# Block 1 attention: seven mask rows in the operands and GpSimd triangles in place of mask matmuls on the transposed scores, with three smaller edits

## What was changed

The mask matmul of the transposed scores is left out. Seven more rows in each operand (now 108 instead of 101 on the contracted side) mask whole blocks of 32 keys; row m holds 1 for keys from 32(m+1) on, and -1e30 for queries below that. The rest of each triangle is zeroed by GpSimd after the exponential, with two `affine_select` per group of four heads, and `weighted_values` waits for these. The scatters are issued in pairs between those, sixteen pairs from the second group of sequence 2 to the first group of sequence 6, each pair after the one before it has landed. Three smaller edits go with it: the share of a slot's row is copied out of the ring, so that the load of a later slot tile no longer waits for a result; the DMA that zeroes the slots of block 1 is issued in block 0's shared expert instead of in its routed experts; and VectorE's two `low_x` of block 1 are done in sequence 7 instead of 6. The zeroing of a half of the down weights is cut in two.

```diff
-SLOPE_ROW, MAX_ROW, ALL_ROWS = 96, 99, 101
+SLOPE_ROW, MAX_ROW, BLOCK_ROW = 96, 99, 101
+KEYS = 32
+ALL_ROWS = BLOCK_ROW + SEQ // KEYS - 1
...
-                            sp.wait_ge(ey_sb, tile(1, j + 1))
...
+                for n, dst in enumerate((QS, KS)):
+                    sp.dma_start(dst[slot][BLOCK_ROW:ALL_ROWS],
+                                 block_rows_dram[n].unsqueeze(1).to_broadcast([ALL_ROWS - BLOCK_ROW, H, SEQ]))\
+                      .then_inc(qk_landed[slot], 16)
...
-            def scatter_halves(together):
-
-                pool.wait_ge(halves_low, NCH)
-                pool.wait_ge(s_zeroed1, 16)
-                for n in range(2 * NTOK):
-                    r, t = n // NTOK, n % NTOK
-                    if n % NTOK == 0:
-                        if r:
-                            pool.wait_ge(scattered[1], 16 * NTOK)
-                            pool.tensor_tensor(rows1[:, :, 0], own_places[:, NTOK:], slotf[:, NTOK:], ALU.subtract)
-                            pool.tensor_copy(rows1[:, :, 1], share[:, :, 1]).then_inc(labels_set, 1)
-                        pool.wait_ge(labels_set, r + 1)
-                    elif n % together == 0:
-                        pool.wait_ge(scattered[1], 16 * n)
-                    pool.indirect_dma_start(out=slots1_dram,
-                                            out_offset=bass.IndirectOffsetOnAxis(ap=slot_of[:, n:n + 1], axis=0),
-                                            in_=rows1[:, t, :], in_offset=None).then_inc(scattered[1], 16)
-
...
+            pool.memset(block_rows[:, 0], 0.0)
+            pool.memset(block_rows[:, 1], 1.0).then_inc(rows_set, 1)
+            pool.wait_ge(rows_set, 4)
+            for n, fill in enumerate((-1e30, 0.0)):
+                ins = pool.affine_select(block_rows[:, n], block_rows[:, n], [[1, SEQ]], ALU.is_ge, fill, base=-KEYS,
+                                         channel_multiplier=-KEYS)
+            ins.then_inc(rows_set, 1)
...
+            def keep_earlier_keys(bb, g):
+
+                pool.wait_ge(exd, after(12 * bb + 3 * g + 3))
+                first, last = exps0[:, g % 2, :, 0:P], exps1[:, g % 2]
+                pool.affine_select(first, first, [[0, 4], [1, P]], ALU.is_ge, 0.0, base=0, channel_multiplier=-1)
+                pool.affine_select(last, last, [[0, 4], [1, P]], ALU.is_ge, 0.0, base=0, channel_multiplier=-1)\
+                    .then_inc(ex_masked, 1)
+
+            def places():
+                pool.wait_ge(ex_set, once(1, 1))
+                pool.iota(own_places, [[P, 2 * NTOK]], base=-2 * NTOK * P, channel_multiplier=1,
+                          allow_small_or_imprecise_dtypes=True)
+                pool.iota(unused_places, [[P, SLOTS[1]]], base=2 * NTOK * P, channel_multiplier=1,
+                          allow_small_or_imprecise_dtypes=True).then_inc(places_set, 1)
+                pool.wait_ge(places_set, 1)
+
+            def second_labels():
+                pool.wait_ge(scattered[1], 16 * NTOK)
+                pool.tensor_tensor(rows1[:, :, 0], own_places[:, NTOK:], slotf[:, NTOK:], ALU.subtract)
+                pool.tensor_copy(rows1[:, :, 1], share[:, :, 1]).then_inc(labels_set, 1)
+
+            def scatter_halves(first, last):
+
+                if first == 0:
+                    pool.wait_ge(s_zeroed1, 16)
+                pool.wait_ge(labels_set, first // NTOK + 1)
+                if first:
+                    pool.wait_ge(scattered[1], 16 * first)
+                for n in range(first, last):
+                    pool.indirect_dma_start(out=slots1_dram,
+                                            out_offset=bass.IndirectOffsetOnAxis(ap=slot_of[:, n:n + 1], axis=0),
+                                            in_=rows1[:, n % NTOK, :], in_offset=None).then_inc(scattered[1], 16)
+
+            keep_earlier_keys(0, 0)
             reciprocal_deviation(NCH - 1)
-            for c in range(NCH):
-                low_halves(c)
-            pool.wait_ge(ex_set, once(1, 1))
-            pool.iota(own_places, [[P, 2 * NTOK]], base=-2 * NTOK * P, channel_multiplier=1,
-                      allow_small_or_imprecise_dtypes=True)
-            pool.iota(unused_places, [[P, SLOTS[1]]], base=2 * NTOK * P, channel_multiplier=1,
-                      allow_small_or_imprecise_dtypes=True).then_inc(places_set, 1)
-            pool.wait_ge(places_set, 1)
-            scatter_halves(4)
-            pool.wait_ge(st_ps, after(12 * (NSEQ - 1)))
-            pool.memset(dn1[1].bitcast(F32), 0.0).then_inc(dn_zero, 1)
-            for kind in range(2):
-                pool.wait_ge(part_stored[kind], 32 * NCH)
-            pool.memset(hs1[:, :, INNER:D], 0.0).then_inc(pads_set, 1)
+            keep_earlier_keys(0, 1)
+            low_halves(0)
+            keep_earlier_keys(0, 2)
+            low_halves(1)
+            keep_earlier_keys(0, 3)
+            keep_earlier_keys(1, 0)
+            low_halves(2)
+            keep_earlier_keys(1, 1)
+            low_halves(3)
+            keep_earlier_keys(1, 2)
+            places()
+            keep_earlier_keys(1, 3)
+            keep_earlier_keys(2, 0)
+            keep_earlier_keys(2, 1)
+            for bb in range(2, NSEQ):
+                for g in range(4):
+                    if bb > 2 or g >= 2:
+                        keep_earlier_keys(bb, g)
+                    at = 4 * (bb - 2) + g - 1
+                    if 0 <= at < NTOK:
+                        if at == NTOK // 2:
+                            second_labels()
+                        scatter_halves(2 * at, 2 * at + 2)
+                    if bb == NSEQ - 1 and g < 2:
+                        pool.memset(dn1[1].bitcast(F32)[:, g * E1 // 2:(g + 1) * E1 // 2, :], 0.0).then_inc(dn_zero, 1)
+                    if bb == NSEQ - 1 and g == 2:
+                        for kind in range(2):
+                            pool.wait_ge(part_stored[kind], 32 * NCH)
+                        pool.memset(hs1[:, :, INNER:D], 0.0).then_inc(pads_set, 1)
...
                         h = column(4 * g + 2 * (part % 2) + n)
-                        pe.matmul(bank[:, n * queries_:(n + 1) * queries_], k[:, h, kt * P:(kt + 1) * P],
-                                  q[:, h, kt * P:SEQ], start=(n == 0), stop=False, skip_group_check=True)
-                    pe.matmul(bank[:].rearrange("p (n q) -> p n q", n=heads)[:, :, 0:P], identb,
-                              mask_k.unsqueeze(1).to_broadcast([P, heads, P]), start=False, stop=True,
-                              skip_group_check=True).then_inc(st_ps, 1)
+                        mm = pe.matmul(bank[:, n * queries_:(n + 1) * queries_], k[:, h, kt * P:(kt + 1) * P],
+                                       q[:, h, kt * P:SEQ], start=(n == 0), stop=(n == heads - 1), skip_group_check=True)
+                    mm.then_inc(st_ps, 1)
 
             def weighted_values(bb, g):
 
-                pe.wait_ge(exd, after(12 * bb + 3 * g + 3))
+                pe.wait_ge(ex_masked, 4 * bb + g + 1)
...
-                        act.wait_ge(xg_landed[j % XRING], landings(1, j, XRING, SLOTS[0]))
+                        act.wait_ge(slot_labelled, j + 1)
                         act.activation(ys1[:, j % YRING, :], PS[6 + j % 2][:, 0:D], ACT.Identity,
-                                       scale=xg1[:, j % XRING, 1:2]).then_inc(ey_sb, 1)
+                                       scale=slot_share[:, j:j + 1]).then_inc(ey_sb, 1)
...
-                if n == 20:
-                    act.wait_ge(s_zrow, 1)
-                    act.dma_start(slots1_dram.rearrange("(n p) d -> p n d", p=P),
-                                  zrow[:].unsqueeze(1).to_broadcast([P, SLOTS[1], ROW])).then_inc(s_zeroed1, 16)
...
+                if k == 4:
+                    act.wait_ge(s_zrow, 1)
+                    act.dma_start(slots1_dram.rearrange("(n p) d -> p n d", p=P),
+                                  zrow[:].unsqueeze(1).to_broadcast([P, SLOTS[1], ROW])).then_inc(s_zeroed1, 16)
...
-                    dve.tensor_tensor(returns_to[:, j:j + 1], xg1[:, j % XRING, 0:1], unused_places[:, j:j + 1], ALU.add)\
-                       .then_inc(slot_labelled, 1)
+                    place, part = xg1[:, j % XRING, 0:1], xg1[:, j % XRING, 1:2]
+                    dve.tensor_tensor(returns_to[:, j:j + 1], place, unused_places[:, j:j + 1], ALU.add)
+                    dve.tensor_copy(slot_share[:, j:j + 1], part).then_inc(slot_labelled, 1)
...
-                dve.wait_ge(dn_zero, 1)
                 for n in range(0, 4, 2):
+                    dve.wait_ge(dn_zero, n // 2 + 1)
                     dve.tensor_copy(dn1[1][0:INNER - P, 4 * n:4 * n + 8, :],
                                     dn_stage[0:INNER - P, n:n + 2, :, D:2 * D]).then_inc(dn_dve, 1)
...
-                if u == NSEQ - 2:
+                if not ahead:
                     low_x(1, 0)
                     low_x(1, 1)
-                if not ahead:
                     last_down_weights()
...
```

(36 more changed lines are left out.)

## What the kernel has to compute

```python
scores = jnp.einsum('bqhd,bkhd->bhqk', q, k) * scale          # 16 heads of 16
bias = slopes[:, None, None] * rel[None, :, :]
causal = pos[None, :] <= pos[:, None]
scores = jnp.where(causal[None, None], scores + bias[None], jnp.finfo(scores.dtype).min)
attn = jax.nn.softmax(scores, axis=-1)
out = jnp.einsum('bhqk,bkhd->bqhd', attn, v).reshape(B, S, H)
...
y0 = _mlp(xf, sw1, sw2, sw3).astype(jnp.float32)
def step(y, ws):
    e1, e2, e3, we = ws
    out = _mlp(xf, e1, e2, e3).astype(jnp.float32)
    return (y + out * we[:, None], None)
```

## Baseline

| | before |
|---|---|
| median of 3 executions | 679.96 us (678.69 to 683.5) |
| the profiled execution's own time | 682.36 us |
| its span | 680.6 us |
| TensorE matmul busy | 608.7 us (89%) |
| VectorE busy | 412.2 us (61%) |
| ScalarE busy | 307.8 us (45%) |
| GpSimd busy | 182.3 us (27%) |
| mean granted TensorE clock | 0.976 of full speed |
| share of TensorE in the chain that ended last | 68% |

### Its profile

The page is one execution under the profiler, slowest core; times in us unless marked ns, Lnnn a source line. Parts: engine busy times, 40 slices in busy tenths (PEclk is TensorE's granted clock), DMA queues, the critical chain, the costliest instruction groups (busy, mean ns, idle before and its releaser), DMA issues.

```text
span 680.6 us, 12936 instructions
## 1 busy us (share of the span) xinstructions
PE 608.7 (89%) x4224; PEld 482.2 (71%) x4224; DVE 412.2 (61%) x1033; ACT 307.8 (45%) x654; POOL 182.3 (27%) x202
## 2 busy tenths in 40 slices
PE   4989998998999999999768897999898989899984
PEld 4858887998898888778545565576675667777663
DVE  6376657554454465575778566666565366667477
ACT  2223433565454443443245534345443746556542
POOL 0227540300004441400123110544402015555300
PEclk9999998999999999999987988999998999999998
DMA  9903562638923610134517404565898005545463
GB/s 318 301 31 120 163 207 76 221 115 255 316 76 88 196 47 19 54 123 102 105 63 187 85 11 149 137 151 189 183 191 180 2 25 151 154 141 151 132 203 105
DMA packets 82089, 93.99 MB, mean 138 GB/s; under 512 B 18335, under 2 KB 74610, under 8 KB 80210
## 3 DMA queue, kind: packets, MB, share of 16 engines
q1 hardware_dynamic: 68618, 68.04, 36.5%
q0 software_dynamic: 6864, 18.79, 8.6%
q10 hardware_dynamic: 6544, 6.34, 3.0%
HBM read 51.44 MB, written 41.57 MB: 137 GB/s over the span
## 4 chain that ended last, share of the span: by engine, by line
PE 68%; DVE 16%; DMA 8%; issue 4%; ACT 3%; SPq 1%; ACTq 0%; POOLq 0%; DVEq 0%; POOL 0%
PE bank L959 11%; PE bank L1048 9%; PE bank L1085 6%; PE bank L1138 4%; PE bank L791 4%; DMA xn<-slots 3%; PE bank L884 3%; PE bank L979 3%; PE bank L1062 2%; PE bank L1219 2%; PE bank L836 2%; PE bank L1201 2%; PE bank L1174 2%; DVE mneg L2152 2%; PE bank L1147 2%
## 5 line engine op out<-in xcount | busy, mean ns | idle before, releaser
L2152 DVE TENSOR_REDUCE mneg<-bank 128x2 f32<-128x512 f32 (+1 forms) x96 | 62.5, 684 | 32.0 <-PE bank L1176 31.6
L777 POOL DMA_INDIRECT results_by_token<-ys,logits x47 | 45.7, 973 | 75.8 <-ACT ys L1553 59.2
L707 POOL DMA_INDIRECT rets<-results,slot_of x32 | 34.2, 1069 | 112.9 <-DMA results<-ys 73.7
L2058 DVE TENSOR_TENSOR hs<-bank,gs 128x176 f32<-128x176 f32 x86 | 29.3, 340 | 45.6 <-ACT gs L1535 44.9
L1174 PE MATMUL bank<-KS,QS 99*128 99x256 bf16 (+1 forms) x256 | 37.0, 253 | 17.7 <-DVE mneg L2152 13.2
L1535 ACT ACTIVATE gs<-bank 128x176 f32<-128x176 f32 x86 | 27.2, 318 | 52.7 <-PE bank L1048 52.5
L2014 DVE TENSOR_TENSOR hf<-bank,sg 128x512 f32<-128x512 f32 x33 | 22.7, 688 | 46.2 <-PE bank L959 46.2
L675 POOL DMA_INDIRECT slots<-gu,slot_of x32 | 31.2, 977 | 66.6 <-DVE gu L1891 32.9
L1504 ACT ACTIVATE sg<-bank 128x512 f32<-128x512 f32 x33 | 19.8, 599 | 58.3 <-PE bank L959 58.3
L1639 ACT ACTIVATE exps_first_keys<-bank 128x512 f32<-128x512 f32 x64 | 35.0, 598 | 24.5 <-PE bank L1203 24.4
L658 POOL DMA_INDIRECT slots<-xn,slot_of x32 | 34.7, 1083 | 37.6 <-issue 29.8
(11 more groups left out here) (246 smaller groups left out, 1662.5 us busy)
## 6 DMA issues: line engine op xcount, KB each, us to landing
projection_parts<-parts SPq DMA_DIRECT2D x8, 768.0 KB, 4.0
QS<-projection_parts SPq DMA_DIRECT2D x16, 384.0 KB
KS<-projection_parts SPq DMA_DIRECT2D x16, 384.0 KB
slots<-zrow ACTq DMA_DIRECT2D x1, 6063.0 KB, 27.4
xn<-slots SPq DMA_DIRECT2D x47, 129.0 KB, 2.2
slots<-zrow SPq DMA_DIRECT2D x1, 4992.0 KB, 19.5
xn<-slots SPq DMA_DIRECT2D x39, 128.0 KB, 2.6
results<-ys SPq DMA_DIRECT2D x39, 128.0 KB, 1.7
```

Of the source, the lines that this page charges most:

```text
L777: pool.indirect_dma_start(out=returned_dram, out_offset=bass.IndirectOffsetOnAxis(ap=returns_to[:, j:j + 1], axis=0), in_=ys1[:, j % YRING ...
L2152: dve.tensor_reduce(mneg[:, qt, first:first + 2 * heads - 1:2], PS[6 + p % 2][:].rearrange("p (n k) -> p n k", n=heads), AX.X, ALU.max, ne ...
```

## Forecast, written ahead of the run

TensorE was taken to be near its limit, with block 1's attention chain mostly matmuls. Terms: 680 - 6 - 4 - 1.5 + 2 + 2 = about 672 us, range 659 to 688.

## Timing with the edit

Change in run time: +2.4%.

The changed kernel takes 698.26 us (median of 4 runs, 695.51 to 699.08) where the kernel before, run beside it, takes 681.73 us: a ratio of 1.0238, 95% interval 1.0182 to 1.0294. It is slower by 2.4%, and outside the predicted range.

The account below looks back on a forecast made before the run.

Parts of the forecast that it names:

- I count 2 us: Block 1's attention, GpSimd: issuing scatters and waiting for landings in pairs before the next group's masks loses 2 us.
- strongest other side: Block 1's attention: pair cycle of 2.2 + 4.4 us outlasts a group, sixteen pairs delay masks 1.5 us each; 694 us.
- the late weights that it feared: Block 1's experts: the last scatter lands later and the weights come late behind it; part of the 694 us case.
- masks hidden in sequences 0 to 6 by the lead of one group: Block 1's attention: products with the values run a group behind the transposed scores, hiding GpSimd's masks; no loss counted.
- The size of the mask: GpSimd in block 1's attention: two affine_selects of 512 elements take an estimated 1.2 to 1.8 us for each group.
- the 2 us for sequence 7: Block 1's attention, sequence 7: no other work fills in and zeroing of down weights stands between masks; 2 us lost.
- the smaller edits: Slot loads, subtractions and zeroing DMA: forecast gains of 4 us, 1.5 us and nothing, 5.5 us together.
- the earlier loads of the slot tiles: Experts' slot tiles: copying the share out of the ring lets tiles load earlier; 4 us gained of TensorE's 4.5 us standing.
- moving the two subtractions: Block 1's attention: moving them out of sequence 6 takes up to 2.27 us off the chain; 1.5 us counted.
- moving the DMA of zeros: Zeroing of block 1's slots: the DMA moves between stages; nothing counted.
- The mask matmuls: Block 1's attention on TensorE: removing them takes some 8.7 us off the chain, of which 6 us was counted.

Follow-up runs that it names:

- the three runs with 9.9 to 11.7 us: Changed kernel with each pair of scatters waiting one pair further back (680.12 us), with no landing waits between pairs (678.27 us), or without the affine_selects (679.53 us).

## Afterwards

### Why the prediction was wrong

**The main cause.** The changed kernel is 2.4% slower because GpSimd, which works its queue off in order, has the masks and the scatters of the token rows in one queue, and TensorE's products with the values now wait for the masks. TensorE stood 23.6 us for them, a wait that the kernel before does not have, and its stretch of attention grew from 175.3 to 199.6 us. With the landing waits between the pairs taken out the kernel took 678.3 us, with the triangles taken out 679.5 us, with both out 667.4 us, and with the triangles in and no scatter on GpSimd 669.7 us. The mask part of the change as a whole costs 28.7 us: the other edits alone gave 669.6 us. About a third of the loss came as slower matmuls, for which the prediction has no term: the granted TensorE clock of that stretch was 0.88 (0.95 before), and its 1317 matmuls kept TensorE busy 155.5 us, against 143.4 us at a clock of 0.96 with waits and triangles out: 12 of the 36 us between those two kernels there. The Trainium skill, "PSUM — Partial Sum Buffer", section "Engine vs sequencer instructions", calls the queues of ScalarE, VectorE and GpSimd strict first-in, first-out; the trace agrees, with masks that stood behind 6.68 us of another transfer's landing while their data had been ready.

**Step that failed: "I count 2 us" for the waits for landings.** The prediction saw that scatters issued in pairs put a wait for a landing, 4.4 us by its count, in front of the next group's masks. It also wrote the case in which a turn of issue and landing outlasts a group of heads, as its strongest other side, with 694 us. It then counted 2 us and kept that case out of its range. With the waits between the pairs out the kernel took 678.3 us in place of 698.3, so they cost 20.0 us. The mistake can be seen in its own numbers: a turn of 2.2 + 4.4 us was set against a group of about 5 us, so the other side was the sum, not the exception. A wait that was harmless in the kernel before, where nothing stood behind it that TensorE needed, was priced by its old effect. That 694 us came so near is partly luck: its sixteen times 1.5 us, 24 us, is close to the 23.6 us of standing, but these were ten waits of 0.2 to 6.8 us, the clock was not in it, and the late weights that it feared did not come.

**Step that failed: masks hidden in sequences 0 to 6 by the lead of one group.** The size of the mask was right (1.2 to 1.8 us forecast, two times 0.65 us measured). So was the 2 us for sequence 7 (2.4 us in the changed kernel), and the lead does hide the masks of the other sequences when GpSimd issues no scatters. With the scatters it does not, even where no pair waits for the last one: TensorE still stood 9.9 us, and the kernel took 678.3 instead of some 667 to 670 us. Of the 9.9 us, 2.5 are in sequence 7, 4.9 stand behind two other waits in the same queue (for the first labels and for the first sixteen landings), and at most 2.5 are left for the work: masks and issue of a pair take 3.66 us, and groups come 3.12 us apart in the middle of a sequence. The prediction added up masks and issue as separate terms and never set their sum against the shortest distance of two groups; it used the average, about 5 us.

**Step that was mis-sized: the smaller edits.** Forecast 5.5 us (4 for the earlier loads of the slot tiles, 1.5 for moving the two subtractions, nothing for moving the DMA of zeros), measured 12 us together. The DMA of zeros shows most: block 0's experts, from first to last gate matmul, took 86.1 us with the smaller edits alone and 86.2 us in the changed kernel, 90.9 us before. TensorE was busy 36.59 of 40 us between 140 and 180 us before, when most of the 6 MB of zeros were written (from 158.7 us on), and all of it after. The slot loads gave 1.3 us of the 4 (82.9 to 81.6 us for block 1's experts): 4.5 us of waiting for them were taken away, but TensorE's idle time there shrank by only 2.2 us. The subtractions gave about 2.7 us. They are still on the chain, in sequence 7, at 2.35 us, but from the output projection of sequence 5 to that of sequence 6 it took 15.9 us with the smaller edits alone and 20.4 us before, and from there to the first expert gate 16.4 and 14.6 us. In sequence 6 they had cost more than their own time: before, behind the wait for them, the granted clock was 0.52 from 521.5 to 528.4 us. These three make some 9 of the 12 us; where the rest comes from is open.

**The mask matmuls: left open.** The forecast was 6 us. With both costs on GpSimd out, and the mask matmuls gone, the kernel took 667.4 us; with the mask matmuls and the smaller edits 669.6 us. The intervals of the two ratios (0.9774 to 0.9827, and 0.9778 to 0.9837) overlap nearly whole, so that gain is not shown to be anything. TensorE did get free: in the stretch of attention it was busy 155.4 us with the smaller edits alone and 143.4 us without the mask matmuls, both at a clock of 0.96, and the stretch went from 171.1 to 163.5 us. But the first of these executions was 7 us slower than its kernel's median, so the difference may be its own.

**What the loss is not.** The seven more rows in the operands cost no time that shows: one transposed product took 258 ns on average before and 260 ns after, on 101 and on 108 rows. Later weights behind the later scatters cost nothing that shows: from the output projection of sequence 6 to the first expert gate 14.6 us became 16.4 us, but it took the same 16.4 us with the smaller edits alone, where the last scatter was issued at 489 us and not at 530 us. That is the moved subtractions.

### What to carry to other kernels

When an engine off the critical path is given work that the critical engine waits for, everything else in that engine's queue can join the critical path too: waits for transfers that cost nothing before are then paid, here with 20 us. Add up one turn of the queue (work, issue and the wait for a landing) and set it against the shortest distance of two turns, not the average. When the same sum gives the bad case as plainly as the good one, the range must hold it. And look at the granted clock before taking the standing for the whole loss.

### What the runs showed of the hardware

In the changed kernel a scatter of 128 rows landed in 2.6 us at the median, but the slowest took 8.2 us. The long landings on the chain came mostly just behind the loads of the next sequence's operands; the queue of those loads on its timeline, and the chain's landings:

```profile
437.82 1.19 SPq L575 DMA_DIRECT2D QS<-projection_parts  x2
439.06 1.22 SPq L575 DMA_DIRECT2D KS<-projection_parts  x2
...
477.31 1.18 SPq L575 DMA_DIRECT2D QS<-projection_parts  x2
478.54 1.48 SPq L575 DMA_DIRECT2D KS<-projection_parts  x2
497.76 1.17 SPq L575 DMA_DIRECT2D QS<-projection_parts  x2
498.98 1.23 SPq L575 DMA_DIRECT2D KS<-projection_parts  x2
```

```profile
443.80 5.96 DMA slots<-gu,slot_of
...
479.97 8.14 DMA slots<-gu,slot_of
...
490.15 2.55 DMA slots<-gu,slot_of
...
501.82 7.90 DMA slots<-gu,slot_of
...
511.76 2.46 DMA slots<-gu,slot_of
```

Scatters issued within 4 us behind such loads took 4.6 to 8.1 us to land, and the next ones 2.5 us. While the one of 8.14 us was under way the 16 DMA engines were busy 83% of the time, and 29% during the next, of 2.55 us. The Trainium skill, "DMA: Bandwidth & Descriptors", section "Issuing engines are not separate DMA queues", says that transfers from all engines run on the same 16 DMA engines and interleave; these rows agree, but no run here moved the loads to show that they are the cause. If they are, a wait for the landing of one transfer is also a wait for others' transfers, which its own size does not tell.

TensorE's granted clock fell where it stood long. The longest stand for the masks, and the same output projection twice:

```profile
514.03 1.10 PE L1264 MATMUL bank<-exps_first_keys,v 128*32 128x256 f32 x8 [6.77 <-POOL exps_last_keys L762]
...
515.49 3.78 PE L838 MATMUL bank<-a,aoT 128*128 128x256 f32 x8
...
553.32 1.99 PE L838 MATMUL bank<-a,aoT 128*128 128x256 f32 x8
```

The granted clock was 0.98 from 496 to 506.8 us, before this stand, and 0.50 from 514 to 520 us, the lower of its two levels (1.2 GHz). There the eight matmuls took 3.78 us, and 1.99 us two sequences later. Over the whole stretch of attention the clock was 0.88 with 23.6 us of standing for GpSimd, 0.93 in the three runs with 9.9 to 11.7 us, and 0.96 with 2.5 us or none.
